# Adjacency product with two layer norms: one stage for each step, two slots of high parts, GpSimd on one slice in four

## What was changed

- Steps of a visit's last part that shared a stage get stages of their own on each engine; most come earlier, and `SPACING`, the least distance of two FIRST visits' last parts, goes from 9 to 11.
- The ring goes from 8 to 9 slots and the slots of high parts from 3 to 2.
- VectorE makes the low part of three slices of a batch and GpSimd that of the fourth. ScalarE and TensorE wait for both.
- In FIRST visits of rows 1 to 5 the last chunk of the first half comes in among those of the second half (`LATE`). Visits of row 1 are no longer listed by hand.

```diff
-RING = 8
-HIGHS = 3
+BY_VECTOR = 3
+RING = 9
+HIGHS = 2
...
 EVACUATE = 2
-ADD_X = 5
+TO_ROWS = 2
+ADD_X = 4
 LAST_COLUMN = 5
-ADD_H = 6
-STATS = 7
+ADD_H = 5
+STATS = 6
+DEVIATION = 7
+SCALES = 7
 NORMALISE = 8
+TO_COLUMNS = 8
 TURN_BACK = 10
-PART = 11
+DENSE = 10
+PART = 10
 BIAS = 12
-SPLIT_Y = 13
+HIGH_Y = 13
+LOW_Y = 13
 STORE_PART = 12
 LOAD_H = 15
-SPACING = 9
+SPACING = 11
...
 LAST_SUM = 2
-LAST_ROWS = 3
-LAST_STATS = 5
+LAST_ROWS = 2
+LAST_STATS = 4
+LAST_DEVIATION = 5
 LAST_SCALES = 6
+LAST_NORMALISE = 6
 LAST_STORE = 7
...
+LATE = {1: 6, 2: 4, 3: 2, 4: 1, 5: 1}
...
+        one, two = halves
+        if i in LATE:
+            late = LATE[i]
+            steps += one[:-1] + two[:late] + one[-1:] + two[late:]
+        else:
+            steps += one + two
...
             def lower(n):
                 t = n % RING
                 dve.wait_ge(high_ready, n + 1)
-                nc.vector.tensor_tensor(low[:, t, :, :], adj_in[:, t, :, :],
-                                        high[n % HIGHS][:, :, :].bitcast(F32), ALU.subtract).then_inc(low_ready, 1)
+                nc.vector.tensor_tensor(low[:, t, 0:BY_VECTOR, :], adj_in[:, t, 0:BY_VECTOR, :],
+                                        high[n % HIGHS][:, 0:BY_VECTOR, :].bitcast(F32),
+                                        ALU.subtract).then_inc(low_ready, 1)
...
                     act.wait_ge(low_ready, n - HIGHS + 1)
+                    act.wait_ge(low_by_pool, n - HIGHS + 1)
...
         @block.gpsimd
         def _(pool):
+            def lower(n):
+                t = n % RING
+                pool.wait_ge(high_ready, n + 1)
+                nc.gpsimd.tensor_tensor(low[:, t, BY_VECTOR:BATCH, :], adj_in[:, t, BY_VECTOR:BATCH, :],
+                                        high[n % HIGHS][:, BY_VECTOR:BATCH, :].bitcast(F32),
+                                        ALU.subtract).then_inc(low_by_pool, 1)
...
             for n in range(TOTAL):
+                lower(n)
                 beside(n)
...
                 for s in range(BATCH):
+                    if s == BY_VECTOR:
+                        pe.wait_ge(low_by_pool, n + 1)
                     for to, split, _, ends in targets(n):
```

More of the change, by code:

```diff
@@ L74, in plan @@
     visits, steps = [], []
-    visits += [(FIRST, i, half) for i in range(2) for half in range(2)]
+    visits += [(FIRST, 0, half) for half in range(2)]
     steps += [(half, c, False) for c in range(chunks) for half in range(2)]
[L79 to L83, removed]
+    for i in range(1, chunks):
+        halves = []
         for half in range(2):
@@ L96, in plan @@
                 k += 1
-            steps += [(v, c, known) for _, v, c, known in sorted(order)]
+            halves.append([(v, c, known) for _, v, c, known in sorted(order)])
+        one, two = halves
[4 more added lines that the diff above has]
+            steps += one + two
     def last(r, half):
@@ L279, in bass_adj_resnorm @@
         low_ready = sem("low_ready")
+        low_by_pool = sem("low_by_pool")
         highs_used = sem("highs_used")
@@ L473, in beside @@
                     moments(nat, meanvar, bn_ready, stats_ready, e)
-                for e in due(FIRST, n, NORMALISE):
+                for e in due(FIRST, n, SCALES):
                     scales(e)
@@ L479, in beside @@
                     add_bias(e)
-                for e in due(FIRST, n, SPLIT_Y):
+                for e in due(FIRST, n, LOW_Y):
                     low_of_y(e)
@@ L601, in beside @@
                     last_column(e)
-                for e in due(FIRST, n, STATS):
+                for e in due(FIRST, n, DEVIATION):
                     deviation(e)
@@ L607, in beside @@
                     turn_back(e)
-                for e in due(FIRST, n, BIAS):
+                for e in due(FIRST, n, HIGH_Y):
                     high_of_y(e)
-                for f in due(LAST, n, LAST_STATS):
+                for f in due(LAST, n, LAST_DEVIATION):
                     last_deviation(f)
-                for f in due(LAST, n, LAST_SCALES):
+                for f in due(LAST, n, LAST_NORMALISE):
                     last_normalise(f)
@@ L796, in beside @@
             def beside(n):
-                for e in due(FIRST, n, EVACUATE):
+                for e in due(FIRST, n, TO_ROWS):
                     to_rows(e)
-                for e in due(FIRST, n, NORMALISE):
+                for e in due(FIRST, n, TO_COLUMNS):
                     to_columns(e)
-                for e in due(FIRST, n, TURN_BACK):
+                for e in due(FIRST, n, DENSE):
                     dense(e)
```

## The program it belongs to

```python
x = layernorm(x + 0.9 * (adj @ x) + 0.1 * h)                # adj: 8192 x 8192 f32, x and h: 8192 x 128
fc = x @ W + b
d_inv = 1 / (sqrt(adj.sum(axis=1)) + 1e-8)
out = layernorm(x + (adj * d_inv[:, None] * d_inv[None, :]) @ fc)
```

## The kernel as it stood

| | before |
|---|---|
| time, median of 3 runs | 1620.78 us (1620.29 to 1621.58) |
| the profiled execution: time, span | 1624.87 us, 1622.8 us |
| PE busy | 1484.5 us, 91% |
| DVE busy | 1063.6 us, 66% |
| ACT busy | 894.6 us, 55% |
| POOL busy | 44.3 us, 3% |
| granted TensorE clock, mean | 0.967 |
| HBM | 274 GB/s over the span |

### Profiler output for the unedited kernel

How to read it: one execution, slowest core, us unless ns; L and a number is a source line. 1 busy time by engine, 2 the same in 40 slices (tenths; PEclk the granted TensorE clock), 3 DMA queues, 4 the chain that set the end, 5 groups by cost and what they waited for, 6 DMA issues and landing times.

```text
span 1622.8 us, 16316 instructions
## 1 busy us (share of the span) xinstructions
PE 1484.5 (91%) x6464; PEld 1212.3 (75%) x6464; DVE 1063.6 (66%) x1009; ACT 894.6 (55%) x947; POOL 44.3 (3%) x88
## 2 busy tenths in 40 slices
PE   5887897999999999999999999999999998977765
PEld 4676686787888888888878878888888887765554
DVE  5886676567666656655576666657656766956555
ACT  6885555555555555444455554546545546745554
POOL 0000000000000000000000000000000000000000
PEclk9999898999999999999999999999999999998888
DMA  9998685688777777666778877878877878986850
GB/s 376 360 335 319 239 309 210 243 305 284 270 273 279 272 245 266 233 241 223 264 280 286 308 257 281 310 271 288 295 273 278 306 277 318 366 302 232 287 191 32
DMA packets 65514, 445.78 MB, mean 275 GB/s; under 512 B 7840, under 2 KB 8096, under 8 KB 14240
## 3 DMA queue, kind: packets, MB, share of 16 engines
q1 hardware_dynamic: 59040, 423.78, 73.1%
q0 software_dynamic: 6400, 20.98, 3.5%
HBM read 434.24 MB, written 10.49 MB: 274 GB/s over the span
## 4 chain that ended last, share of the span: by engine, by line
PE 71%; DVE 14%; ACT 11%; issue 3%; DMA 1%; ACTq 0%; POOLq 0%; POOL 0%; SPq 0%; DVEq 0%
PE acc L749 47%; PE acc L758 22%; DVE low L368 10%; ACT high L525 7%; DMA x_raw<-in_x_dram 1%; ACT normed L593 1%; DVE bn L393 1%; ACT x_raw L512 1%; PE nat L793 1%; ACT normed L559 1%; DVE x_sum L355 1%; ACT std L585 0%; DVE acc_sb L450 0%; PE nat L767 0%; ACT side L540 0%
## 5 line engine op out<-in xcount | busy, mean ns | idle before, releaser
L368 DVE TENSOR_TENSOR low<-adj_in,high 128x2048 fp32r<-128x2048 f32 x400 | 907.4, 2288 | 502.1 <-ACT high L525 501.6
L525 ACT CAST high<-adj_in 128x2048 fp32r<-128x2048 f32 x400 | 754.7, 1919 | 269.4 <-PE acc L749 238.6
L749 PE MATMUL acc<-high,x_split 128*128 128x512 f32 x2304 | 651.3, 403 | 74.5 <-ACT high L525 71.1
L749 PEld LDWEIGHTS acc<-high,x_split 128*128 128x128 f32 x2304 | 439.9, 193 | 175.8 <-issue 53.6
L749 PE MATMUL acc<-high,y_split 128*128 128x512 f32 x1792 | 510.4, 397 | 30.1 <-ACT high L525 30.1
L749 PEld LDWEIGHTS acc<-high,y_split 128*128 128x128 f32 x1792 | 341.0, 191 | 106.4 <-issue 35.2
L758 PE MATMUL acc<-low,x_split 128*128 128x512 f32 x1152 | 368.4, 395 | 0.0
L758 PE MATMUL acc<-low,y_split 128*128 128x512 f32 x896 | 297.9, 394 | 0.0
L758 PEld LDWEIGHTS acc<-low,x_split 128*128 128x128 f32 x1152 | 220.7, 192 | 47.4
L758 PEld LDWEIGHTS acc<-low,y_split 128*128 128x128 f32 x896 | 171.0, 191 | 36.4
L573 ACT ACTIVATE y_split<-nat,dinv_all 128x128 fp32r<-128x128 f32 x56 | 16.0, 368 | 71.1 <-DVE nat L424 71.1
(11 more groups left out here) (58 smaller groups left out, 340.2 us busy)
## 6 DMA issues: line engine op xcount, KB each, us to landing
adj_in<-in_adj_dram SPq DMA_DIRECT2D x400, 1024.0 KB, 5.3
part_scratch<-normed POOLq DMA_DIRECT2D x19, 256.0 KB, 5.4
x_raw<-in_x_dram SPq DMA_DIRECT2D x8, 512.0 KB, 7.7
h_in<-in_L_gnn_h_dram POOLq DMA_DIRECT2D x16, 256.0 KB, 4.3
part_in<-part_scratch POOLq DMA_DIRECT2D x16, 256.0 KB, 5.6
out_dram<-normed POOLq DMA_DIRECT2D x16, 256.0 KB, 4.7
normed<-part_scratch POOLq DMA_DIRECT2D x8, 256.0 KB, 4.3
part_scratch<-h_in POOLq DMA_DIRECT2D x5, 256.0 KB, 5.3
```

The costliest lines, as they stand in the source:

```text
L368: nc.vector.tensor_tensor(low[:, t, :, :], adj_in[:, t, :, :], high[n % HIGHS][:, :, :].bitcast(F32), ALU.subtract).then_inc(low_ready, 1)
L525: nc.scalar.copy(high[n % HIGHS][:, :, :], adj_in[:, t, :, :]).then_inc(high_ready, 1)
L749: last = nc.tensor.matmul(to, split[:, k * BATCH + s, u, :], high[n % HIGHS][:, s, :], start=begins_here and s == 0 and u == 1, stop=False)
```

## On the chip

Faster: a run takes 4.6% less time than it did.

The kernel after takes 1545.88 us (1545.55 to 1548.38, 4 runs) against 1621.18 us: a ratio of 0.954, 95% interval 0.952 to 0.955, some 75 us less. The profiled execution's span is 1543.5 us against 1622.8 us. In all that follows a hundredth of the ratio is 16.2 us. A difference between two runs is that of their ratios, each to the kernel before measured beside it (1621.2 to 1623.1 us); it can be 2 us off the difference of the two times, and its 95% interval is some 4 us to either side.

A forecast was written before the change was run, and what follows sets the result against it. TensorE was taken to bound the middle, never idle from 480 to 640 us, with much to win only early and at the end. Sum: 1621 - 38 - 24 + 8 = 1567 us, range 1530 to 1615.

The forecast's parts named there:

- two terms of 62 us together: Terms of the forecast sum: 24 us off early, 38 us off at the end.
- The places of the loss: TensorE loses about 32 us from 160 to 320 us and 82 us from 1440 us to the end.
- The early part: Early, spacing 11 ends TensorE's two 10.3 us waits for low y: 20.6 us off, plus some 3 us of clock.
- the two LAST ones: At the end, ScalarE's two waits a visit for VectorE: 53.9 us for the moments, 37.8 us for the shift.
- 38 us were taken for the LAST stages: At the end, moments a stage before the deviation save 38 of ScalarE's 53.9 us wait.
- the wait for the shift: At the end, ScalarE's 37.8 us wait stays, since scales and normalise still share stage 6.
- The two slots: Slots of high parts: side steps of 1.5 us just fit; 8 us added for those that don't.
- the prediction's count: Two slots leave ScalarE's 1.92 us cast some 3.5 us between release and need; 1.5 us side steps just fit.
- The rival: Light batches: GpSimd's and VectorE's slices exclude each other, 2.9 us instead of 2.64, giving back 75 us, 1642 us; slower overall 0.12.
- the 2.64: TensorE's us for a light batch of 12 matmuls at 0.22 us each, from 726 matmuls in 160 us.

## Looking back

### Why the prediction was right, and which of its steps were not

The main cause: the steps of a FIRST visit's last part have stages of their own. Putting only these stages back, with 8 ring slots and three slots of high parts, cost 69 us (1608.2 against 1539.3 us); with the ring of 9 and the two slots of the change it cost 111 us (1658.5 against 1545.9 us). Differences here are those of the ratios to the kernel before measured beside each run, and can be 2 us off those of the times. ScalarE works in order. Before, a step of it that needed VectorE's result of the same stage waited, since VectorE did its own low part first, and that low part needed the high part that ScalarE had just made. The wait was 3 to 5 us on average, and in it ScalarE made no high part, so that the next one came late for TensorE: putting the shared stages back raised TensorE's waits for high parts, between 126 and 1300 us, from 0.5 to 34.5 us with three slots. Of the 69 us, 53 are idle time of TensorE and 16 its lower clock (0.975 against 0.983 in the mean).

In ScalarE's order of time in the first visit, before and then after (start, duration, idle time before it in brackets), `std` and `normed` show the wait:

```profile
139.96 0.26 ACT L549 ACTIVATE std<-side,eps_sb 128x4 f32<-128x4 f32 x1 [3.88 <-DVE side L397]
140.12 1.89 ACT L525 CAST high<-adj_in 128x2048 fp32r<-128x2048 f32 x1
144.85 1.50 ACT L559 ACTIVATE normed<-nat,shift,scale 128x128 f32<-128x128 f32 x4 [2.84 <-DVE shift L406]
```
```profile
145.23 0.26 ACT L568 ACTIVATE std<-side,eps_sb 128x4 f32<-128x4 f32 x1 [1.16 <-DVE side L415]
145.40 1.90 ACT L544 CAST high<-adj_in 128x2048 fp32r<-128x2048 f32 x1
148.25 1.50 ACT L578 ACTIVATE normed<-nat,shift,scale 128x128 f32<-128x128 f32 x4 [0.95 <-DVE shift L424]
```

ScalarE waits for VectorE at four steps of a FIRST visit; the sum of these waits over the run is a sign of the cause and not its price. It was 240 us before and 20 after; with the new stages and three slots it was 67 us, at a lower time than after, and with the shared stages put back 205 us of it at two slots went with a loss of 111 us, 255 us of it at three with 69. Which of the steps brings how much, no run shows, as all were put back together.

Point by point:

- The forecast was 1567 us, faster, in 1530 to 1615 us; 1545.9 us was measured. The way and the range held, the range in part by luck: two terms of 62 us together brought some 22, and one of 69 us was missing. The places of the loss were read rightly: early and at the end, with little to win from 480 to 640 us, where TensorE was already full.
- The early part was put down to the spacing of two visits, 24 us for TensorE's two waits of 10.3 us and the clock behind them. That step failed. With the spacing at 11 and the order of the change, but the FIRST stages of before, those two waits were gone, and the kernel still took 1608.2 us; once the measured 17 us of the LAST stages and 7.5 us of GpSimd's slice are allowed for, some 5 us are left for spacing and order, with an uncertainty as large. The lost time had moved: TensorE's waits for ScalarE's high parts, between 126 and 1300 us, were 13.8 us before, 18.1 with GpSimd's slice alone, and 34.5 there. A wait of TensorE was priced as if nothing stood behind it. What the spacing is worth once the stages are separate stays open: no run has the spacing or the order alone, or the old spacing with the new stages.
- The term that was missing is the FIRST stages. ScalarE's four waits in those visits stood in the trace, 69 us of them from 160 to 400 us, the stretch from which the prediction took TensorE's wait for the low part of y; it used only the two LAST ones. In that stretch, before:

```profile
ACT deg_root L537 <- DVE nat L379: 22.5, 5, 5.1
...
ACT y_split L573 <- DVE nat L424: 20.6, 5, 4.7
...
ACT std L549 <- DVE side L397: 14.7, 4, 3.9
ACT normed L559 <- DVE shift L406: 11.4, 4, 2.8
```

- At the end 38 us were taken for the LAST stages; putting them back alone cost 17 us (1564.5 against 1545.9 us). The mechanism was right, and the size was not: the wait for the moments fell from 57.5 to 7.5 us, but the wait for the shift, which the prediction left as it was, grew from 41.1 to 55.4 us. Of the 35 us won behind the last MID sum, some 20 are the LAST stages' (272.4 us behind it with them put back, 252.1 after) and 11 the FIRST stages' of the last rows (264.8 against 253.8 us, with three slots).
- The two slots were given 8 us, an allowance with no row behind it, and that it came out so near is luck. The swap of a slot of high parts for one of the ring costs 8.4 us with the separate stages (1545.9 against 1539.3 us); with shared stages it cost 50 us (1658.5 against 1608.2 us). That agrees with the prediction's count, by which a cast of 1.92 us and a side step of 1.5 us just fit between a slot's release and the next need; a step that waits 3 us more does not fit.
- The rival, GpSimd and VectorE shutting each other out, is real, but its 75 us were too many, while the sum had put the slice at nothing. A slice on GpSimd took 1.28 us at best and 2.86 us mostly, about what is left of VectorE's 1.76 us and its own behind it. In a run of light batches the pair takes 2.77 us a batch (VectorE's slices start at 1339.32, 1342.08 and 1344.86 us), where TensorE alone needs 2.72 (its low parts start at 805.33 and 808.05 us before), not 2.9 against 2.64: the 2.64 came from a mean over 726 matmuls, of which 40 are shorter ones of the visits' last parts. And 166 of the 288 light batches stand among known ones, which are twice as long on TensorE; between the first and the last MID sum the kernel took 457.2 us with the slice and 457.3 without. The slice cost 7.6 us when added alone to the kernel before (1630.7 against 1623.1 us) and 7.5 us within the change: a kernel with the change but no slice on GpSimd took 1540.4 us.

Four steps lead from the kernel before to the kernel after, each row with what the rows above it have:

| step | time, us | ratio | first MID sum, us |
|---|---|---|---|
| the kernel before | 1621.2 | 1 | 870.4 |
| GpSimd's slice added | 1630.7 | 1.0047 | 879.7 |
| spacing, order and LAST stages of the change | 1608.2 | 0.9912 | 877.1 |
| FIRST stages of the change | 1539.3 | 0.9484 | 824.9 |
| 9 ring slots and 2 slots of high parts: the kernel after | 1545.9 | 0.9536 | 834.2 |

So the slice costs 7.6 us, spacing, order and LAST stages bring 22 (17 of it the LAST stages, by the run that put them back), the FIRST stages bring 69, and the slots cost 8.4: some 75 us in all. The first MID sum, at the same batch in all five, comes 2.6 us earlier by spacing and order, which is no more than the noise of single executions, and 52.2 us earlier by the FIRST stages. The start's 7.7 us are mostly the slice (the first visit's transposes come at 128.6 us with it alone, against 125.1 before) and the slots (132.8 us after, against 129.6 with the old ring and slots); why these cost time there isn't settled.

### What to carry to other kernels

In a pipeline of engines that work in order, the waits to sum are not only those of the engine that bounds the time: look at the engine that feeds it, and at each step of it that waits for a partner whose own work of the same stage comes first. Put the producing step a stage ahead. Their sum tells where to look and not what they cost: here 240 us of them were worth about 69. How deep a buffer must be depends on those waits: here 2 slots (with a ninth ring slot) cost 8 us with them gone and 50 us with them there. And taking away one wait of the bounding engine is worth its length only if the feeding engine could have come earlier, so read that engine's waits in the same stretch before counting it.

### What the runs showed of the hardware

GpSimd's and VectorE's subtractions of two SBUF tensors did not run side by side. After, the durations of the two (shortest, middle, longest in ns) are:

```profile
L385 DVE TENSOR_TENSOR low<-adj_in,high x400: 1739/1759/2895, 11.8 to 1528.4; 128x1536 fp32r<-128x1536 f32 x134
L651 POOL TENSOR_TENSOR low<-adj_in,high x400: 1275/2861/2906, 11.9 to 1528.4; 128x512 fp32r<-128x512 f32 x134
```

Whichever starts second takes longer by about the other's remaining time: GpSimd mostly 2.86 us instead of 1.28, VectorE up to 2.90 instead of 1.76. At 702.58 us a GpSimd slice that started 0.04 us behind VectorE's took 2.87 us; at 174.93 us a VectorE one that started 0.22 us behind GpSimd's took 2.69 us. The Trainium skill, in "SBUF — State Buffer", section "SBUF: two separate sides", says that the two engines share a pair of SBUF ports as an exclusive lock that the second to start has to wait for, for a VectorE instruction with two SBUF inputs against a GpSimd one that reads SBUF; the trace agrees with that.

A tiny VectorE instruction took longer as well. Before and then after, the same addition of a constant on 128x4 in SBUF:

```profile
L383 DVE TENSOR_SCALAR deg_root<-deg_root 128x4 f32<-128x4 f32 x16 | 2.6, 164 | 0.0
```
```profile
L401 DVE TENSOR_SCALAR deg_root<-deg_root 128x4 f32<-128x4 f32 x16 | 18.3, 1144 | 0.0
```

Its mean goes from 164 to 1144 ns, while a reciprocal on the same 128x4 took 172 and then 165 ns; with GpSimd's slice taken back the addition takes 163 ns again. That it waits for GpSimd's slice is a reading; the profile shows it as busy time, not as a wait.
